# A graph network's edge columns: 1563 scatters and 1563 gathers in place of 1568

## The edit

A partition of `describe_edges` and `running_maximum` now holds 1563 edges (200000 / 128, rounded up) instead of 1568, so that the last slab has eleven columns. The scatter leaves out the last five columns of slab 97, which hold only padding, and its waits are capped at what is scattered. The histogram of edges per node keeps the 1568-column layout and gets its own load of the keys.

```diff
-PER = COLS
+PER = -(-EDGES // P)
+LAST_SLAB_EDGES = PER - (SLABS - 1) * SLAB
+SCATTERED = [16 * SLAB * (SLABS // 2), 16 * (SLAB * (SLABS // 2 - 1) + LAST_SLAB_EDGES)]
...
-        for j in range(SLAB):
+        for j in range(SLAB if s < SLABS - 1 else LAST_SLAB_EDGES):
             nc.gpsimd.indirect_dma_start(
                 out=dram["counts"],
...
     for slot in range(2):
-        pool.wait_ge(landed[slot], 16 * SLAB * ((first + count) // 2))
+        pool.wait_ge(landed[slot], min(16 * SLAB * ((first + count) // 2), SCATTERED[slot]))
...
+            sp.dma_start(counted, dram["keys"][1:1 + SORTED].rearrange("(p c) -> p c", p=P)).then_inc(counted_in, 16)
...
-            done(v.tensor_scalar(prev, key, DST_SHIFT, P - 1, ALU.logical_shift_right, ALU.bitwise_and))
-            done(v.tensor_scalar(xor, key, DST_SHIFT + 7, HIGH - 1, ALU.logical_shift_right, ALU.bitwise_and))
+            dve.wait_ge(counted_in, 16)
+            done(v.tensor_scalar(wide_a, counted, DST_SHIFT, P - 1, ALU.logical_shift_right, ALU.bitwise_and))
+            done(v.tensor_scalar(wide_b, counted, DST_SHIFT + 7, HIGH - 1, ALU.logical_shift_right, ALU.bitwise_and))
...
                 done(v.tensor_scalar(needed, needed, float(16 * SLAB), -1.0, ALU.mult, ALU.add), windows_step)
+                settled(windows_step)
+                done(v.tensor_scalar(needed, needed, float(SCATTERED[slot] - 1), None, ALU.min), windows_step)
...
-        last_gathered = [sem(f"last_slab_gathered_{q}") for q in range(4)]
+        last_parts = [(a, min(a + QUARTER, LAST_SLAB_EDGES)) for a in range(0, LAST_SLAB_EDGES, QUARTER)]
+        last_gathered = [sem(f"last_slab_gathered_{q}") for q in range(len(last_parts))]
...
-                for j in range(SLAB):
+                for j in range(SLAB if s < LAST_SLAB else LAST_SLAB_EDGES):
                     edge = s * SLAB + j
...
-            pool.wait_ge(last_written, 64)
+            pool.wait_ge(last_written, 16 * len(last_parts))
...
-            maxima = dram["maxima"][0:P * PER, :].rearrange("(p s c) f -> p s (c f)", p=P, s=SLABS)
+            maxima = dram["maxima"][0:P * PER, :].rearrange("(p c) f -> p (c f)", p=P)
```

More of the change, by code:

```diff
@@ L56 @@
 LOWEST = -3.4028234663852886e38
-assert SORTED >= EDGES and SLABS % 2 == 0
+assert SORTED >= EDGES and SLABS % 2 == 0 and 8 < LAST_SLAB_EDGES <= SLAB
 assert 1 << SLAB_EDGE_BITS == SLAB * P and PAD_NODE >> 9 == WINDOWS and PAD_NODE >> 7 < 64
@@ L644, in sem @@
             return ctx.enter_context(nc.semaphore(name))
-        prev, key, xor = (sb(name, [P, PER], I32)[:] for name in ("key_before", "key", "key_changes"))
+        wide_a, key, wide_b = (sb(name, [P, COLS], I32)[:] for name in ("key_before", "key", "key_changes"))
+        prev, key, xor = wide_a[:, :PER], key[:, :PER], wide_b[:, :PER]
+        counted = sb("counted_keys", [P, COLS], I32)[:]
+        counted_in = sem("counted_keys_in")
         same, ones_row = sb("same_dst", [P, PER], F32)[:], sb("ones_row", [P, PER], F32)
@@ L651, in describe_edges @@
         kept = sem("edge_rows_kept")
-        low, high = sb("dst_low", [P, PER], BF16), sb("dst_high", [P, PER], BF16)
+        low, high = sb("dst_low", [P, COLS], BF16), sb("dst_high", [P, COLS], BF16)
         iota_f = sb("iota_row", [P, P], F32)
@@ L744, in _ @@
             done(v.tensor_scalar(table_index[:], key, (1 << DST_SHIFT) - 1, None, ALU.bitwise_and))
-            done(v.tensor_scalar(prev, key, DST_SHIFT, P - 1, ALU.logical_shift_right, ALU.bitwise_and))
-            done(v.tensor_scalar(xor, key, DST_SHIFT + 7, HIGH - 1, ALU.logical_shift_right, ALU.bitwise_and))
+            dve.wait_ge(counted_in, 16)
+            done(v.tensor_scalar(wide_a, counted, DST_SHIFT, P - 1, ALU.logical_shift_right, ALU.bitwise_and))
+            done(v.tensor_scalar(wide_b, counted, DST_SHIFT + 7, HIGH - 1, ALU.logical_shift_right, ALU.bitwise_and))
             settled()
-            done(v.tensor_copy(low[:], prev))
-            done(v.tensor_copy(high[:], xor))
+            done(v.tensor_copy(low[:], wide_a))
+            done(v.tensor_copy(high[:], wide_b))
             settled()
@@ L1726, in maxima @@
             def maxima(pair, slot, again, final=False):
-                first = pair * (2 * SLAB) + slot * SLAB
-                v.tensor_copy(cap_slots[:, slot, :], mem["cap"][:, bass.ds(first, SLAB)]).then_inc(masks, 1)
+                first, edges = pair * (2 * SLAB) + slot * SLAB, LAST_SLAB_EDGES if final else SLAB
+                v.tensor_copy(cap_slots[:, slot, :edges], mem["cap"][:, bass.ds(first, edges)]).then_inc(masks, 1)
                 dve.wait_ge(masks, pair * 2 + (slot + 1))
@@ L1733, in maxima @@
                     dve.wait_ge(written[slot], pair * 16)
-                for j in range(SLAB):
+                for j in range(edges):
                     if final and j % QUARTER == 0:
-                        dve.wait_ge(last_gathered[j // QUARTER], 16 * QUARTER)
+                        a, b = last_parts[j // QUARTER]
+                        dve.wait_ge(last_gathered[j // QUARTER], 16 * (b - a))
                     before = best[:, slot, j - 1, :] if j else best[:, 1 - slot, SLAB - 1, :]
@@ L1741, in maxima @@
                                            in1=rows[:, slot, j, :], op0=ALU.min, op1=ALU.max).then_inc(step, 1)
-                dve.wait_ge(step, first + SLAB)
+                dve.wait_ge(step, first + edges)
                 if not final:
@@ L1806, in _ @@
             pe.wait_ge(step, PER)
-            nc.tensor.transpose(psum[:, 1, 0:P], best[:, 1, SLAB - 1, :], ident[:]).then_inc(join_turned, 1)
+            nc.tensor.transpose(psum[:, 1, 0:P], best[:, 1, LAST_SLAB_EDGES - 1, :], ident[:]).then_inc(join_turned, 1)
             pe.wait_ge(join_step, 5)
@@ L1826, in _ @@
             sp.dma_start(dram["maxima"][NO_EDGE_ROW:NO_EDGE_ROW + 1, :], zero_row[:]).then_inc(zero_out, 16)
-            maxima = dram["maxima"][0:P * PER, :].rearrange("(p s c) f -> p s (c f)", p=P, s=SLABS)
+            maxima = dram["maxima"][0:P * PER, :].rearrange("(p c) f -> p (c f)", p=P)
             def put(pair, slot):
                 sp.wait_ge(step, pair * (2 * SLAB) + (slot + 1) * SLAB)
-                sp.dma_start(maxima[:, bass.ds(pair * 2 + slot, 1), :].rearrange("p s c -> p (s c)"),
+                sp.dma_start(maxima[:, bass.ds(pair * (2 * SLAB * FEAT) + slot * (SLAB * FEAT), SLAB * FEAT)],
                              best[:, slot].rearrange("p c f -> p (c f)")).then_inc(written[slot], 16)
@@ L1837, in _ @@
             put(SLABS // 2 - 1, 0)
[L1838 to L1841, removed]
+            for a, b in last_parts:
+                at = LAST_SLAB * SLAB
+                sp.wait_ge(step, at + b)
+                sp.dma_start(maxima[:, (at + a) * FEAT:(at + b) * FEAT],
+                             best[:, 1, a:b, :].rearrange("p c f -> p (c f)")).then_inc(last_written, 16)
             sp.wait_ge(places_in, 16)
```

## The computation

```python
h = relu(layernorm(x))
h = relu(h @ enc_w1.T + enc_b1) @ enc_w2.T + enc_b2
for w in conv_w:                                   # 5 steps
    agg = segment_sum((h @ w)[src], dst)           # 200000 edges
    h = gru(agg, h)
x = x + sigmoid(relu(relu(h) @ dec_w1.T + dec_b1) @ dec_w2.T + dec_b2)

h  = relu(layernorm(x))
hw = einsum('ni,rio->rno', h, weight)              # 9 relations
agg = segment_max(hw[rel, src] + bias[rel], dst)   # 0 where a node has no edge
x = x + relu(hw[-1] + agg + bias[-1])
```

## Baseline

| what | value |
|---|---|
| measured time, median of 3 | 5799.85 us |
| profiled execution: its time / its span in the trace | 5790.16 us / 5788.4 us |
| scatters, L128 | 1568, 426.2 to 2420.5 us (start of the first and the last) |
| gathers, L1696 | 1568, 3734.8 to 5704.5 us |
| TensorE busy | 2207.2 us (38%) |
| VectorE busy | 1808.6 us (31%) |
| GpSimd busy | 3062.6 us (53%) |

### Profiler output for the unedited kernel

How to read it: one execution, slowest core, us unless ns; L and a number is a source line. 1 busy time by engine, 2 the same in 40 slices (tenths; PEclk the granted TensorE clock), 3 DMA queues, 4 the chain that set the end, 5 groups by cost and what they waited for, 6 DMA issues and landing times. The chain is left out here.

```text
span 5788.4 us, 32097 instructions
## 1 busy us (share of the span) xinstructions
PE 2207.2 (38%) x10044; PEld 1141.3 (20%) x10044; DVE 1808.6 (31%) x3806; ACT 389.6 (7%) x643; POOL 3062.6 (53%) x3201
## 2 busy tenths in 40 slices
PE   1215522320334456799999999810000000000001
PEld 1114511110112222344444444410000000000001
DVE  9979930100000101141111122632223222232224
ACT  1100003100000000031111122100000000000000
POOL 0007777777777777500000000177777777777776
PEclk8555556665667778899999999955555555555555
DMA  9410001111212233447777766533333333333333
GB/s 412 196 45 11 0 1 35 32 45 39 60 57 59 85 115 107 126 122 253 234 226 243 230 223 203 215 104 109 103 103 103 106 108 103 103 103 107 106 103 96
DMA packets 517902, 699.14 MB, mean 121 GB/s; under 512 B 107717, under 2 KB 455878, under 8 KB 505110
## 3 DMA queue, kind: packets, MB, share of 16 engines
q1 hardware_dynamic: 415862, 591.03, 29.8%
q0 software_dynamic: 101920, 106.58, 7.0%
HBM read 477.37 MB, written 220.01 MB: 120 GB/s over the span
## 5 line engine op out<-in xcount | busy, mean ns | idle before, releaser
L1696 POOL DMA_INDIRECT gathered<-scratch_table,late_parts x1568 | 1493.1, 952 | 1791.0 <-ACTq L1641 1313.4
L128 POOL DMA_INDIRECT scratch_counts<-cells x1568 | 1511.4, 964 | 484.0 <-issue 477.7
L1740 DVE SCALAR_TENSOR_TENSOR best<-best,cap_slots,gathered 128x128 f32<-128x128 f32 x1568 | 554.9, 354 | 1325.1 <-DMA gathered<-scratch_table,late_parts 1260.6
L1805 PE MATMUL banks<-identity,all_through_spread 128*128 128x128 f32 x1 | 0.4, 446 | 1866.6 <-DVE all_through_spread L1758 1866.6
L1524 DVE SCALAR_TENSOR_TENSOR difference<-banks,packed,gate_r 128x512 f32<-128x512 f32 (+1 forms) x65 | 46.8, 720 | 1676.9 <-ACT gate_z L1381 1676.7
L1250 PE MATMUL banks<-counts_window,m_parts 128*128 128x512 f16 (+1 forms) x1274 | 289.5, 394 | 702.0 <-DMA counts_window<-scratch_counts 701.1
L1143 PE MATMUL banks<-counts_window,m_parts 128*128 128x512 f16 (+1 forms) x2548 | 532.9, 367 | 4.1 <-DMA counts_window<-scratch_counts 3.2
L1805 PEld LDWEIGHTS banks<-identity,all_through_spread 128*128 128x128 f32 x1 | 0.2, 183 | 1866.6 <-issue 1866.6
L1250 PE MATMUL banks<-counts_window,late_parts 128*128 128x512 f16 (+1 forms) x1274 | 291.6, 390 | 85.1 <-DMA counts_window<-scratch_counts 65.6
L1143 PEld LDWEIGHTS banks<-counts_window,m_parts 128*128 128x128 f16 x2548 | 242.1, 98 | 291.7 <-issue 26.6
L1250 PEld LDWEIGHTS banks<-counts_window,m_parts 128*128 128x128 f16 x1274 | 127.3, 104 | 864.5 <-issue 726.6
(11 more groups left out here) (250 smaller groups left out, 2243.3 us busy)
## 6 DMA issues: line engine op xcount, KB each, us to landing
counts_window<-scratch_counts SPq DMA_DIRECT2D x48, 3200.0 KB, 11.8
counts_window<-scratch_counts SPq DMA_DIRECT2D x48, 3072.0 KB, 11.9
scratch_maxima<-best SPq DMA_DIRECT2D x97, 1024.0 KB, 4.0
scratch_counts<-zeros SPq DMA_DIRECT2D x13, 6272.0 KB, 51.2
counts_window<-scratch_counts SPq DMA_DIRECT2D x55, 512.0 KB, 6.2
scratch_counts<-cells POOLq DMA_INDIRECT x1568
scratch_table<-counts_window SPq DMA_DIRECT2D x49, 512.0 KB, 2.6
gathered<-scratch_table,late_parts POOLq DMA_INDIRECT x1568, 2.5
```

Of the source, the lines that this page charges most:

```text
L128: nc.gpsimd.indirect_dma_start(out=dram["counts"], out_offset=bass.IndirectOffsetOnAxis(ap=indices[:, s, j:j + 1], axis=0), in_=counts[:, ...
L1696: nc.gpsimd.indirect_dma_start(out=rows[:, slot, j, :], out_offset=None, in_=dram["table"], in_offset=bass.IndirectOffsetOnAxis(ap=mem["ta ...
L1740: v.scalar_tensor_tensor(out=best[:, slot, j, :], in0=before, scalar=cap_slots[:, slot, j:j + 1], in1=rows[:, slot, j, :], op0=ALU.min, op ...
```

## Measured

About level: a run takes 0.35% less time than it did.

| what | before | after |
|---|---|---|
| measured time, median | 5799.85 us (5795.69 to 5802.31, 7 runs) | 5779.89 us (5770.64 to 5782.72, 7 runs) |
| profiled execution: its time / its span | 5790.16 / 5788.4 us | 5770.64 / 5768.9 us |
| first gather / last gather starts | 3734.78 / 5704.52 us | 3722.71 / 5686.16 us |

The ratio is 0.9965 with a 95% interval of 0.9956 to 0.9975: 20.0 us less by the medians, 19.5 us by the two spans. Both profiled executions are quicker than the median of their kernel, so the traces are compared by stretches, and the parts are then timed alone.

The account below looks back on a forecast made before the run. GpSimd's gathers were taken to bound the last stage, and TensorE's wait for window 11's load to lie on the path; 14.2 + 6.6 = 20.8 us less gave 5779 us, with a range of 5773 to 5793 us.

Parts of the forecast that it names:

- 14.2 us from the scatters: TensorE at window 11: the 12.82 us wait for its second half goes, and the pass behind runs 1.4 us quicker.
- 6.6 us from the gathers: Last stage, bound by GpSimd: five fewer gathers give 6.2 us, three maxima instead of four another 0.4 us.
- The five scatters' own issue: GpSimd's last scatters: leaving five out saves no issue time, as window 12's load waits for TensorE.
- the end behind the last gather: Last part of the gather stage: three maxima instead of four (1.51 us for four), 0.4 us less.
- the load should be there in time: Window 11's second half: without the padding writes its load arrives in time and TensorE's 12.82 us wait goes.
- a rival that would keep the whole wait: Window 11's load: the half-padded column keeps the tail alive, only the gathers count, about 5793 us; no chance of its own.
- 1.4 us from a quicker second pass: Window 11's second pass on TensorE: 48 matmuls take 10.5 us instead of 11.95 once the pause is gone.
- The rival that did not come: GpSimd's first scatters: odd 1563 columns hold them up, 11 operations at 2 us more, about 5802 us; no chance of its own.

## Review

### Why the forecast held, and which of its steps did not

The forecast was 5779 us in two terms, 14.2 us from the scatters and 6.6 us from the gathers; the measured median is 5779.89 us, against 5799.85.

**The main cause.** The columns with only padding wrote 128 neighbouring 2-byte cells each. Around the issue of the last of them (2418 to 2422 us) the scatter packets took 230 ns instead of 12 ns, and the load of window 11's second half, on the same 16 DMA engines, landed late: TensorE waited 12.82 us for it. Without the five scatters it waits 3.10 us. Left out alone, with all gathers in place, they brought 12.4 us (5787.21 against 5799.61 us). Keeping every scatter and only moving the spare cells 64 bytes apart brought 15.9 us (5783.75 us), and the wait was gone. So the cause is the place of the writes. By which path they hold the load up, in the DMA engines or in the memory that both reach, stays open: in the changed kernel the load's packets are still slowed (86 ns each) in 4 us in which no scatter packet runs. The five scatters' own issue, 1.26 us each, counted for nothing: the load of window 12, the only one that waits for them, was held 28.4 us longer by TensorE, which had yet to read the half that it replaces.

The Trainium skill, page "DMA: Bandwidth & Descriptors", section Specifications, has a DMA engine read, modify and write for a transfer under 512 bytes. All of these scatters write 2 bytes and took 11 to 12 ns a packet where the cells lay apart, so the size alone does not tell the two cases from each other; the place does. No run shows the reading back itself.

**The gathers.** Forecast: five gathers of 1.24 us and one maximum less, 6.6 us. With 1563 gathers and all the scatters put back the kernel took 5792.59 us, 7.0 us less. In the traces the run of gathers is 6.29 us shorter; the end behind the last gather gave 1.1 us rather than 0.4.

**The step that missed: "the load should be there in time".** It was not; 3.10 us of the wait are left, 3.71 us with the scatters' part alone. With the spare cells apart nothing is left. What the changed kernel still writes to neighbouring spare cells at that place is the eleventh column, half of it padding, and the load's packets slow down behind it (86 ns each, 51 ns just before). The forecast had this half column only as a rival that would keep the whole wait and leave 5793 us; about a quarter of the wait stayed. That the half column is all of this rest was not tried by itself.

**The second miss: 1.4 us from a quicker second pass.** It was to take about 10.5 us without the wait; it took 12.22 us, and 11.95 before. The granted clock of TensorE was 0.86 over this pass and 0.88 before, so in both a part ran at the lower level of 1.2 GHz behind the wait (0.50 over the first 2.63 us of the pass before). With the spare cells apart and no wait, the last 48 matmuls ran at 1.00, the upper level of 2.4 GHz, and took 10.22 us. So this step failed because the step before it did. These are the rows of the kernel before, of the changed kernel and of the version with the spare cells apart (stretch and length, then busy us and count of PE, PEld, DVE, ACT and POOL, then granted clock, DMA share, GB/s):

```profile
2441.27:2453.22 11.95, 11.95 (x48) 4.96 (x48) 0.00 (x0) 0.00 (x0) 0.00 (x0) 0.88 0.01 1
...
2428.02:2440.24 12.22, 12.22 (x48) 5.02 (x48) 0.00 (x0) 0.00 (x0) 0.00 (x0) 0.86 0.00 0
...
2432.00:2442.22 10.22, 10.22 (x48) 4.42 (x46) 0.00 (x0) 0.00 (x0) 0.00 (x0) 1.00 0.00 0
```

Two other passes gave time that the forecast had not counted. The first pass over window 11 took 12.26 us in place of 13.63. Window 12's second pass took 2.85 us in place of 4.42, and there the granted clock was 1.00 in place of 0.62, most of the pass before at the lower level. TensorE had waited about as long for its load just before, 2.58 and 2.49 us; why the clock fell in one and not in the other the traces do not show. Nor do the runs show that this gain is the change's: with the gathers' part alone, which keeps the padding scatters and a wait of 9.96 us, this pass took 2.85 us too. This is the row of the kernel before:

```profile
2484.10:2488.60 4.50, 4.42 (x48) 4.16 (x48) 0.00 (x0) 0.01 (x1) 0.00 (x0) 0.62 0.01 4
```

And these are the kernel after's, the second of them later in the same stage:

```profile
2471.20:2474.20 3.00, 2.85 (x48) 2.68 (x48) 0.00 (x0) 0.07 (x1) 0.00 (x0) 1.00 0.02 5
...
3254.50:3258.50 4.00, 3.74 (x16) 2.91 (x16) 1.06 (x2) 1.42 (x4) 0.00 (x0) 0.57 1.10 348
```

So that 14.2 us for the scatters comes near what was measured is in part luck: misses cancelled, and alone the scatters brought 12.4 us. In the traces the changed kernel is 2.16 us ahead when window 11 starts, 10.8 us more behind its two passes, and 1.5 us more behind window 12: 14.47 us. At 3254.5 us it gives back 1.66 us: behind a wait of 0.26 us the clock is granted at 0.57, near the lower level, for a few matmuls that the trace before runs at 1.00 behind an equal wait. The gathers start 12.07 us earlier. The 2.16 us are not the change's as far as runs show: 1.94 of them are there at the hundredth scatter behind the first (557.97 against 559.91 us), where the version with the gathers' part alone, with the same operations up to there, has none (559.96 us).

**The rival that did not come.** Operations over an odd 1563 columns might have held up GpSimd's first scatters (the 5802 us forecast for it are 5801 by its own terms, 11 times 2 us on 5779). The hundredth scatter behind the first starts 132.57 us after it, against 133.73 us in the kernel before; with the gathers' part alone, which has those operations and the extra load of the keys, it is 133.80 us, and the 7.0 us were kept.

### What to carry to other kernels

Before an off-path transfer is priced at nothing, look at what its packets cost in the DMA queues: five scatters of 128 two-byte values, 1280 bytes in all, cost 12 us by delaying a load that ran beside them. Padding that is written to a heap of neighbouring dummy cells is worth leaving out or spreading; spreading alone brought 15.9 us here, against 12.4 us for leaving five of the columns out, though the two intervals (ratios of 0.9963 to 0.9982 and 0.9969 to 0.9987) overlap. And time the parts of a change alone when a total comes out as forecast, since the total can hide steps that missed both ways.

### What the runs showed of the hardware beyond what was expected

Where the small writes go to neighbouring cells, the packets of the other queue slow down as well. These are the DMA queues of the kernel before from 2418 to 2422 us, then from 2422 to 2426 us:

```profile
q1 hardware_dynamic: 1010, 1.03, 164.4%
...
q1 hardware_dynamic: 156, 0.16, 99.9%
q0 software_dynamic: 24, 0.00, 41.9%
```

The load's packets take 104 ns each in the first stretch and 410 ns in the second, where only 39 GB/s are moved. With the spare cells apart the last scatter is issued 3.9 us later, so the stretch from 2422 to 2426 us lies where the first of these two does: it moved 349 GB/s, against 259 in the kernel before, and behind it the load's packets took 47 ns each (142 of them in 6.9% of 16 engines for 6 us). The Trainium skill, "DMA: Bandwidth & Descriptors", section Specifications, gives about 358 GB/s as the HBM limit for each core. The 349 GB/s of that stretch lie just under it, but in this case it is no ceiling for every transfer: the first 144 us of the changed kernel, most of them spent filling the count matrix in DRAM with zeros, moved 412 GB/s.

GpSimd's pace differs between executions: the median scatter took 0.958 us in the traces before and after, and 0.962 us in the three experiments', which over 1568 scatters makes 6 us. Differences of this size between two single traces say nothing on the change.
